# First down tile written straight to the sum, second added by VectorE, silu's table loaded early, second h made first

## Chip, cores and metric

The kernel runs on all 8 cores of one Trainium2 chip. Every core computes 256 of the 2048 output rows, and the cores do not talk to each other. The metric is device microseconds (us) of the slowest core.

## The reference

`x` is 2048 x 512. Two branches start from its layer norm, one attention head of width 128 and a gated feed-forward layer of inner width 1792 with int4 weights that have one scale per 128 inputs:

```python
xn = _layernorm(x)
q, k, v = split(xn @ Wqkv + bqkv)                     # 128 wide each
s = softmax(q @ k.T / sqrt(128)) @ v @ Wo + bo
g = silu((silu(xn @ Wg.T) * (xn @ Wu.T)) @ Wd.T)      # W[o, i] = q[o, i] * scale[o, i // 128]
x = x + s * g
```

## The kernel before

Everything is held transposed, with 256 own rows along the free dimension. Float32 values are split into two fp16 halves ("hi" and "lo"), so that TensorE multiplies fp16 only.

The feed-forward work is a list of **items**, `FFN_ITEMS`. An item is `(kind, tile, at)`. Kinds "g" and "u" are the gate and up products of inner tile `tile` (14 tiles of 128) over one group of 128 inputs `at` (0 to 3). Kind "y" is the down product: inner tile `tile` times output tile `at` (0 to 3). An item is two matmuls with 256 columns. Two items share one PSUM bank and are called a **pair**, numbered in the order of the list. Each item has to be *drained* from PSUM: multiplied by its scale and added up in SBUF. VectorE does multiply and add in one instruction (`accumulate`, L764). ScalarE can only multiply (`drain`, L529), and GpSimd adds what ScalarE wrote to the ring `y_part` (4 tiles): `add_gate_up` for gate and up items (L399), `add_y` for down items, one add of 128x1024 per tile into `ysum` (L385).

When the gate and up items of two tiles (2u, 2u+1) are complete, `silu(u)` on ScalarE (L544), `make_h(u)` on VectorE (L778), `h_hi(u)` on ScalarE (L550) and `h_lo(u)` on GpSimd (L391) make the input of the down items of these two tiles.

Each engine runs its own instructions in the written order, and semaphores link them. TensorE makes pairs 0 to 19 (gate and up of tiles 0 to 3, and down tiles 0 and 1) in between the projections and the attention: they are "early". Pairs 16 and 17 are down tile 0, pairs 18 and 19 down tile 1. The attention runs in 8 steps `kp`: scores (L1182), maximum (L1191), two exponentials on ScalarE (L609, L611), `p` lo on VectorE (L901), weighted values on TensorE (L1206, up to four steps behind). Then the main part begins (`u` from `MAIN` = 2): pairs 20 and up, in five rotating banks, so that a pair waits for the drain of the pair five before it. Pair 18 lies in bank 5, which `silu(1)` overwrites, so `silu(1)` waits for the drain of pair 18. In step 2 the pairs 20 to 27 are gate and up of tiles 4 and 5: ScalarE drains 20, 23, 24 and 27, VectorE drains 21, 22, 25 and 26. VectorE's `normalise_o` (L915, L918) divides the attention by its sums, after which TensorE turns it (`transpose_o`, L1218, placed behind pair 28) and ScalarE and VectorE split it (L626, L924). Pair 30 is the first down item of tile 2 and needs `h_lo(1)`. From step 3 on, a step has 8 gate/up pairs and 4 down pairs.

Names in the profile: `bank` is PSUM, `g`, `u` are the sums of gate and up, `h` is `h32` or its fp16 halves.

Of the kernel before, what the change touches and what calls it, by code (L numbers as in the profile page):

```python
# [31 lines left out]
HT = HID // P  # L32
# [83 lines left out]


def drained_by_vector(item):

    kind, tile, at = item  # L120
    if kind == "y":
        return tile >= OT - 2 or (tile > POOL_Y and at < 2)
    return 0 < at < (HT - 1 if tile in POOL_ADDS else HT)


def added_by_pool(item):

    kind, tile, at = item
    return kind != "y" and tile in POOL_ADDS and at == HT - 1


# [9 lines left out]
def build(nc, x, xT, wqkv, wo, columns, gate_up_q, down_q, outT):  # L141
    with ExitStack() as ctx:
# [67 lines left out]
        with ExitStack() as rows_scope:  # L210
# [22 lines left out]
            sum_inverted o_scaled o_transposed o_hi_ready o_lo_ready  # L233
            attn_product attn_stored last_h_lo_ready dve_small ysum_zeroed ffn_product dve_drained act_drained
            gu_added silu_done h_ready h_hi_ready h_lo_ready y_added final_silu final_scaled
# [40 lines left out]
        def early(pair):  # L276
            return FFN_ITEMS[2 * pair:2 * pair + 2]
# [31 lines left out]
        def _(pool):  # L309
# [11 lines left out]
            nc.gpsimd.memset(v16[:, 1, :, D:], 0.0).then_inc(s["v_ones_ready"], 1)  # L321
            nc.gpsimd.memset(ysum[:], 0.0).then_inc(s["ysum_zeroed"], 1)

# [54 lines left out]
            def add_y(tile):  # L378
                js = [j for j in range(HT) if not drained_by_vector(("y", tile, j))]
                pool.wait_ge(*drained(("y", tile, js[-1])))  # L380
                if tile == 0:
                    pool.wait_ge(s["ysum_zeroed"], 1)
                else:
                    pool.wait_ge(s["y_added"], tile)
                nc.gpsimd.tensor_tensor(ysum[:, js[0]:], ysum[:, js[0]:],  # L385
                                        y_part[:, tile % Y_RING, js[0]:], ALU.add
                                        ).then_inc(s["y_added"], 1)
# [41 lines left out]


            add_y(0)
            add_y(1)
            for u in range(MAIN, len(FFN_STEPS)):
                if u == MAIN:
                    add_gate_up(FIRST_Y)
                if u < PAIRS:
                    h_lo(u - 1)
                if u == MAIN:
                    add_gate_up(FIRST_Y + 1)
                for tile in (2 * u - 4, 2 * u - 3):  # L440
                    if u > MAIN and not drained_by_vector(("y", tile, HT - 1)):
                        add_y(tile)
# [12 lines left out]
        def _(act):  # L455
# [53 lines left out]
            def drain(item):  # L509
                kind, tile, at = item  # L510
                act.wait_ge(*produced(item))
                if kind == "y":
                    if tile >= Y_RING:
                        act.wait_ge(s["y_added"], tile - Y_RING + 1)
                    if tile in POOL_ADDS:
                        act.wait_ge(s["gu_added"], both_added(tile))
                    dst, scale = y_part[:, tile % Y_RING, at, :], down_dq[:, at, tile:tile + 1]
                elif added_by_pool(item):
                    if tile >= Y_RING:
                        act.wait_ge(s["y_added"], tile - Y_RING + 1)  # L520
                    dst, scale = ((y_part[:, tile % Y_RING, 0, :], gate_dq) if kind == "g" else
# [83 lines left out]
            for kp in range(KP):  # L605
                act.wait_ge(s["score_product"], kp + 1)
                if kp >= P_RING:
# [4 lines left out]
                                     ).then_inc(s["exp_done"], 1)  # L612
                if kp >= KP - 2:
                    drain_early(EARLY + kp - (KP - 2))
                if kp == 5:
# [3 lines left out]

            drain_early(AHEAD - 2)  # L620
            drain_early(AHEAD - 1)

# [29 lines left out]
            for u in range(MAIN, len(FFN_STEPS)):  # L652
                for n, item in enumerate(i for i in FFN_STEPS[u] if not drained_by_vector(i)):
                    if n == 2 and u < PAIRS:
                        silu(u - 1)
                    if n == 6 and u < PAIRS:
                        h_hi(u - 1)
# [27 lines left out]
        def _(dve):  # L685
# [64 lines left out]
            def accumulate(item):  # L750
                kind, tile, at = item
                dve.wait_ge(*produced(item))
                if kind == "y":
                    scale = down_dq[:, at, tile:tile + 1]
                    dst = ysum[:, at, :]
                    if drained_by_vector(("y", tile - 1, at)):
                        dve.wait_ge(*drained(("y", tile - 1, at)))
                    else:
                        dve.wait_ge(s["y_added"], tile)
                else:  # L760
# [20 lines left out]
            def accumulate_early(pair):  # L781
                for item in early(pair):
                    accumulate(item)

            def powers_of_two(of):
# [108 lines left out]
            for kp in range(KP):  # L894
                if kp < 2:
                    accumulate_early(13 + kp)
                if kp == KP - 3:
                    accumulate_early(EARLY - 1)
                dve.wait_ge(s["p_hi_ready"], kp + 1)
                dve.wait_ge(s["exp_done"], kp + 1)  # L900
# [8 lines left out]
                if kp == 6:  # L909
                    wo_lo()  # L910

            def normalise_o():
# [30 lines left out]
            for u in range(MAIN, len(FFN_STEPS)):  # L943
                for n, item in enumerate(i for i in FFN_STEPS[u] if drained_by_vector(i)):
                    if u == MAIN and n == 5:
                        normalise_o()
                    if n == (4 if u == MAIN else 3) and u < PAIRS:
                        make_h(u - 1)
                    if u == MAIN + 1 and n == 0:
# [357 lines left out]
```

## Time and profile before

| | |
|---|---|
| median of 3 runs | 117.17 us (117.13 to 117.46) |
| profiled execution, own time | 117.44 us |
| its span, slowest core (core 5) | 115.6 us |
| spans of the 8 cores | 114.3 to 115.6 us |
| busy share on core 5 | PE 84%, VectorE 77%, ScalarE 71%, GpSimd 60% |

The span runs from the first to the last instruction of a core; the time of a run is 1.8 us longer than the longest span in the profiled execution. PE is TensorE's matmuls, DVE is VectorE, ACT is ScalarE, POOL is GpSimd. In a timeline a row gives start, length, engine, line, operation, what it writes and reads, the count, and in brackets how long the engine stood idle before it and what released it. An operation's length contains a part in which the next one has already begun, so the distance from start to start is shorter than the length.

### The profile page before, as it was taken

The numbers are of one execution on the slowest core, as the hardware profiler recorded it, in microseconds if no ns is written. First come the engines' busy times: TensorE is split into PE (matmuls) and PEld (weight loads), VectorE is DVE, ScalarE is ACT, GpSimd is POOL, SyncE is SP. The second block draws the span as 40 slices with busy tenths as digits, with TensorE's granted clock in tenths as the row PEclk, the third lists the DMA queues.
The fourth block names the chain that finished last, engine by engine and source line by source line (L and its number), as shares of the span: only waits on it lengthen the run. The fifth ranks groups of instructions, "written<-read, shape, count | busy, mean of one in ns | idle before, by whom it ended". The sixth has DMA issues, their size and how long they took to land.

```text
span 115.6 us, 2751 instructions; the slowest of 8 cores (114.3 to 115.6 us)
## 1 busy us (share of the span) xinstructions
PE 97.5 (84%) x954; PEld 81.0 (70%) x954; DVE 88.6 (77%) x222; ACT 81.7 (71%) x169; POOL 69.4 (60%) x79
## 2 busy tenths in 40 slices
PE   6940799997899999999999998998999999986500
PEld 6940588896479579668978997976886777664300
DVE  0017899999798955849968776379789899899991
ACT  3000457687556657965999999996989898969740
POOL 7003559999918706208070001999099999999781
PEclk9998555899999999999999999999999999999995
DMA  1899999999999999999400000000000000000004
GB/s 43 186 274 264 301 364 229 227 223 207 160 162 164 180 178 179 186 164 174 90 10 0 6 0 0 0 6 3 0 0 0 6 3 0 0 0 0 9 28 153
DMA packets 6286, 12.07 MB, mean 104 GB/s; under 512 B 256, under 2 KB 2944, under 8 KB 6144
## 3 DMA queue, kind: packets, MB, share of 16 engines
q0 software_dynamic: 2224, 5.51, 30.1%
q1 hardware_dynamic: 3088, 5.24, 15.3%
q10 hardware_dynamic: 960, 1.14, 4.1%
q8 instruction: 8, 0.13, 0.4%
q14 instruction: 6, 0.05, 0.2%
HBM read 16.87 MB, written 0.52 MB: 150 GB/s over the span
## 4 chain that ended last, share of the span: by engine, by line
PE 48%; DVE 23%; ACT 9%; issue 8%; DMA 7%; POOL 1%; DVEq 0%; ACTq 0%; POOLq 0%
PE bank L1110 20%; PE bank L1045 7%; PE bank L1018 7%; DMA x_rows<-x 7%; DVE bn L698 6%; PE bank L982 5%; ACT y_part L529 4%; PE bank L1182 3%; DVE xnT L723 3%; DVE u L764 3%; DVE ysum L764 2%; PE bank L1206 2%; DVE g L764 1%; ACT g L529 1%; PE bank L1063 1%
## 5 line engine op out<-in xcount | busy, mean ns | idle before, releaser
L385 POOL TENSOR_TENSOR ysum<-ysum,y_part 128x1024 f32<-128x1024 f32 (+1 forms) x12 | 25.0, 2083 | 12.0 <-ACT y_part L529 11.0
L1110 PE MATMUL bank<-xnT,gate_up 128*128 128x256 f16 x224 | 30.5, 272 | 1.0 <-DVE u L764 0.7
L1110 PEld LDWEIGHTS bank<-xnT,gate_up 128*128 128x128 f16 x224 | 20.8, 97 | 5.8 <-DVE u L764 2.0
L764 DVE SCALAR_TENSOR_TENSOR g<-bank,gate_dq,g 128x256 f32<-128x256 f32 x37 | 17.7, 478 | 9.0 <-PE bank L1110 5.7
L529 ACT ACTIVATE y_part<-bank,down_dq 128x256 f32<-128x256 f32 x42 | 17.2, 484 | 2.2 <-PE bank L1110 2.2
L1110 PE MATMUL bank<-h,down 128*128 128x256 f16 x112 | 16.0, 272 | 2.1 <-DVE ysum L764 0.7
L764 DVE SCALAR_TENSOR_TENSOR u<-bank,up_dq,u 128x256 f32<-128x256 f32 x37 | 17.5, 474 | 0.0
L698 DVE BATCH_NORM_STATS2 bn<-x_rows 128x6 f32<-128x512 f32 x16 | 10.0, 675 | 8.4 <-DMA x_rows<-x 8.4
L982 PE MATMUL bank<-ident,x_rows 128*128 128x128 f32 x64 | 10.4, 311 | 6.0 <-POOL x_rows L326 5.2
L1110 PEld LDWEIGHTS bank<-h,down 128*128 128x128 f16 x112 | 10.3, 97 | 5.1 <-DVE ysum L764 1.6
L1018 PE MATMUL bank<-xnT,wqkv 128*128 128x256 f16 (+1 forms) x72 | 13.5, 344 | 0.5 <-DVE xnT L723 0.5
L982 PEld LDWEIGHTS bank<-ident,x_rows 128*128 128x128 f32 x64 | 8.6, 162 | 6.9 <-issue 6.2
L462 ACT ACTIVATE xnT<-bank 128x512 f16<-128x512 f32 x16 | 9.0, 595 | 5.3 <-PE bank L982 5.3
L1045 PE MATMUL bank<-wqkv,xnT 128*128 128x128 f16 x192 | 12.2, 219 | 0.0
L363 POOL TENSOR_TENSOR x_mul<-var_eps,minus_half 128x4 f32<-128x4 f32 (+1 forms) x5 | 4.5, 902 | 12.5 <-DVE minus_mean L713 12.5
L1045 PEld LDWEIGHTS bank<-wqkv,xnT 128*128 128x128 f16 x192 | 11.4, 98 | 0.5 <-DVE v L731 0.2
L723 DVE TENSOR_TENSOR xnT<-bank,xnT 128x512 f16<-128x512 f32 x16 | 10.2, 680 | 1.9 <-ACT xnT L462 1.9
L1018 PEld LDWEIGHTS bank<-xnT,wqkv 128*128 128x128 f16 x72 | 7.4, 105 | 5.4 <-DVE xnT L723 0.8
L353 POOL TENSOR_TENSOR k<-k 128x512 f16<-128x512 f32 (+1 forms) x5 | 4.8, 962 | 9.6 <-ACT k L494 9.6
L505 ACT ACTIVATE x_rows<-x_rows,x_add,x_mul 128x512 f32<-128x512 f32 x5 | 4.1, 811 | 8.3 <-POOL x_add L366 8.3
L989 PE MATMUL bank<-ones 128*128 128x128 f16 x100 | 8.3, 263 | 1.1 <-POOL ones_rows L311 1.1
L326 POOL TENSOR_SCALAR x_rows<-x_rows,x_mul,x_add 128x512 f32<-128x512 f32 x11 | 8.4, 777 | 0.5
(121 smaller groups left out, 179.0 us busy)
## 6 DMA issues: line engine op xcount, KB each, us to landing
x_rows<-x SPq DMA_DIRECT2D x3, 1024.0 KB, 19.6
gate_up<-gate_up_q POOLq DMA_DIRECT2D x1, 2560.0 KB, 32.2
down<-down_q POOLq DMA_DIRECT2D x1, 1792.0 KB, 33.8
x_rows<-x SPq DMA_DIRECT2D x2, 512.0 KB, 9.4
gate_up<-gate_up_q POOLq DMA_DIRECT2D x1, 1024.0 KB, 20.0
wqkv<-wqkv ACTq DMA_DIRECT2D x1, 768.0 KB, 10.0
x_res<-xT SPq DMA_DIRECT2D x1, 512.0 KB, 26.3
wo<-wo SPq DMA_DIRECT2D x1, 256.0 KB, 22.2
```

What stands on the lines that cost most here:

```text
L326: nc.gpsimd.tensor_scalar(x_rows[:, t, :], x_rows[:, t, :], x_mul[:, t:t + 1], x_add[:, t:t + 1], ALU.mult, ALU.add).then_inc(s["xn_ready" ...
L385: nc.gpsimd.tensor_tensor(ysum[:, js[0]:], ysum[:, js[0]:], y_part[:, tile % Y_RING, js[0]:], ALU.add).then_inc(s["y_added"], 1)
L462: nc.scalar.activation(xnT[:, 0, :, t * P:(t + 1) * P], xT_ps(t), ACT.Copy).then_inc(s["xn_hi_ready"], 1)
L529: nc.scalar.activation(dst, ffn_out(item), ACT.Copy, scale=scale).then_inc(s["act_drained"], 1)
L698: done = nc.vector.bn_stats(bn6[:, t, :], x_rows[:, t, :])
L723: nc.vector.tensor_tensor(xnT[:, 1, :, t * P:(t + 1) * P], xT_ps(t), xnT[:, 0, :, t * P:(t + 1) * P], ALU.subtract).then_inc(s["xn_lo_read ...
L764: nc.vector.scalar_tensor_tensor(dst, ffn_out(item), scale, dst, ALU.mult, ALU.add).then_inc(s["dve_drained"], 1)
L982: last = nc.tensor.transpose(bank[xT_at(t)][:, i * P:(i + 1) * P], x_rows[:, t, i * P:(i + 1) * P], ident[:])
L989: nc.tensor.matmul(o_ps[:, 0:P], ones16[:], ones16[:], start=True, stop=True)
L1018: last = nc.tensor.matmul(out, wqkv16[:, w, i, w0:w0 + D], xnT[:, a, i, rows], start=(i == 0 and (w, a) == (0, 0)), stop=(i == HT - 1 and ...
L1045: last = nc.tensor.matmul(v_ps[:, n * D:(n + 1) * D], xnT[:, a, i, t * P:(t + 1) * P], wqkv16[:, w, i, 2 * D:3 * D], start=(i == 0 and (a, ...
L1110: last = nc.tensor.matmul(ffn_out(item), w, moving, start=(part == 0), stop=(part == 1))
```

## The change

1. Down tile 0 is no longer written to `y_part` and added to a zeroed `ysum`. ScalarE writes its outputs 0 and 1 (pair 16) straight to `ysum`. VectorE writes outputs 2 and 3 (pair 17) with a multiply (`scale_early`), placed ahead of the last `p` lo.
2. Down tile 1 (pairs 18 and 19) is drained by VectorE with multiply and add, behind the last `p` lo. GpSimd's `add_y(0)` and `add_y(1)` and its memset of `ysum` go away, and `add_gate_up(4)` moves behind `h_lo(1)`.
3. ScalarE loads silu's table right behind the last exponential, by an activation on one column.
4. `silu(1)` moves ahead of ScalarE's first main drain (pair 20), `h_hi(1)` ahead of pair 23; `make_h(1)` moves ahead of VectorE's first main drain (pair 21), and `normalise_o` from behind the first item of pair 25 to ahead of it.

```diff
+def scaled_by_vector(item):
+    kind, tile, at = item
+    return kind == "y" and tile == 0 and at >= 2
...
     if kind == "y":
-        return tile >= OT - 2 or (tile > POOL_Y and at < 2)
+        return scaled_by_vector(item) or tile == 1 or tile >= OT - 2 or (tile > POOL_Y and at < 2)
...
-            nc.gpsimd.memset(ysum[:], 0.0).then_inc(s["ysum_zeroed"], 1)
...
-            add_y(0)
-            add_y(1)
             for u in range(MAIN, len(FFN_STEPS)):
-                if u == MAIN:
-                    add_gate_up(FIRST_Y)
                 if u < PAIRS:
                     h_lo(u - 1)
                 if u == MAIN:
+                    add_gate_up(FIRST_Y)
                     add_gate_up(FIRST_Y + 1)
...
-                    dst, scale = y_part[:, tile % Y_RING, at, :], down_dq[:, at, tile:tile + 1]
+                    dst = y_part[:, tile % Y_RING, at, :] if tile else ysum[:, at, :]
+                    scale = down_dq[:, at, tile:tile + 1]
...
-                if kp >= KP - 2:
-                    drain_early(EARLY + kp - (KP - 2))
+                if kp == KP - 2:
+                    drain_early(EARLY)
...
-            drain_early(AHEAD - 2)
-            drain_early(AHEAD - 1)
+            nc.scalar.activation(act_warm[:], ident[:, 0:1], ACT.Silu)
...
-                    if n == 2 and u < PAIRS:
+                    if n == (0 if u == MAIN else 2) and u < PAIRS:
                         silu(u - 1)
-                    if n == 6 and u < PAIRS:
+                    if n == (2 if u == MAIN else 6) and u < PAIRS:
                         h_hi(u - 1)
...
+            def scale_early(pair):
+                for item in early(pair):
+                    kind, tile, at = item
+                    dve.wait_ge(*produced(item))
+                    nc.vector.tensor_scalar(ysum[:, at, :], ffn_out(item), down_dq[:, at, tile:tile + 1], None,
+                                            ALU.mult).then_inc(s["dve_drained"], 1)
...
+                if kp == KP - 1:
+                    scale_early(EARLY + 1)
                 dve.wait_ge(s["p_hi_ready"], kp + 1)
...
+            accumulate_early(AHEAD - 2)
+            accumulate_early(AHEAD - 1)
...
-                    if u == MAIN and n == 5:
+                    if n == (0 if u == MAIN else 3) and u < PAIRS:
+                        make_h(u - 1)
+                    if u == MAIN and n == 4:
                         normalise_o()
-                    if n == (4 if u == MAIN else 3) and u < PAIRS:
-                        make_h(u - 1)
```

On ScalarE, the order from the last two exponentials on, before. The `y_part<-bank,down_dq` row is pairs 17, 18 and 19:

```order
L609 ACTIVATE p<-bank,exp_scale 128x512
L611 ACTIVATE bank<-bank,exp_scale 128x512
L529 ACTIVATE y_part<-bank,down_dq 128x256 x6
L529 ACTIVATE g<-bank,gate_dq 128x256
L529 ACTIVATE u<-bank,up_dq 128x256
L544 ACT_TABLE_LOAD
L544 ACTIVATE bank<-g 128x512
L529 ACTIVATE y_part<-bank,gate_dq 128x256
L529 ACTIVATE y_part<-bank,up_dq 128x256
L529 ACTIVATE g<-bank,gate_dq 128x256
L529 ACTIVATE u<-bank,up_dq 128x256
L550 ACTIVATE h<-h 128x512
```

The same place now:

```order
L620 ACTIVATE p<-bank,exp_scale 128x512
L622 ACTIVATE bank<-bank,exp_scale 128x512
L631 ACT_TABLE_LOAD
L631 ACTIVATE act_warm<-ident 128x1
L555 ACTIVATE bank<-g 128x512
L540 ACTIVATE g<-bank,gate_dq 128x256
L540 ACTIVATE u<-bank,up_dq 128x256
L561 ACTIVATE h<-h 128x512
L540 ACTIVATE y_part<-bank,gate_dq 128x256
L540 ACTIVATE y_part<-bank,up_dq 128x256
L540 ACTIVATE g<-bank,gate_dq 128x256
L540 ACTIVATE u<-bank,up_dq 128x256
```

Six drains are gone, the table load stands first, and `silu(1)` and `h_hi(1)` have moved up by two and by four drains.

On VectorE, from the split of `wo` to the normalised attention, before:

```order
L887 SCALAR_TENSOR_TENSOR wo<-wo,fit 128x512
L901 TENSOR_TENSOR p<-bank,p 128x512
L764 SCALAR_TENSOR_TENSOR g<-bank,gate_dq,g 128x256
L764 SCALAR_TENSOR_TENSOR u<-bank,up_dq,u 128x256
L764 SCALAR_TENSOR_TENSOR g<-bank,gate_dq,g 128x256
L764 SCALAR_TENSOR_TENSOR u<-bank,up_dq,u 128x256
L778 TENSOR_TENSOR h<-bank,u 128x512
L764 SCALAR_TENSOR_TENSOR g<-bank,gate_dq,g 128x256
L915 RECIPROCAL inv_sum<-bank 128x2
L918 TENSOR_SCALAR o_norm<-bank,inv_sum 128x128 x2
```

And now, where the four `ysum` additions are pairs 18 and 19:

```order
L905 SCALAR_TENSOR_TENSOR wo<-wo,fit 128x512
L800 TENSOR_SCALAR ysum<-bank,down_dq 128x256 x2
L921 TENSOR_TENSOR p<-bank,p 128x512
L774 SCALAR_TENSOR_TENSOR ysum<-bank,down_dq,ysum 128x256 x4
L788 TENSOR_TENSOR h<-bank,u 128x512
L774 SCALAR_TENSOR_TENSOR g<-bank,gate_dq,g 128x256
L774 SCALAR_TENSOR_TENSOR u<-bank,up_dq,u 128x256
L774 SCALAR_TENSOR_TENSOR g<-bank,gate_dq,g 128x256
L774 SCALAR_TENSOR_TENSOR u<-bank,up_dq,u 128x256
L938 RECIPROCAL inv_sum<-bank 128x2
L941 TENSOR_SCALAR o_norm<-bank,inv_sum 128x128 x2
```

Six instructions have come in, two of them ahead of the last `p` lo; `h` now stands ahead of the four drains of pairs 21 and 22, and the reciprocal ahead of pair 25.

On GpSimd, between `add_gate_up(2)` and the end of step 2, before and now:

```order
L391 TENSOR_TENSOR h<-h 128x512
L385 TENSOR_TENSOR ysum<-ysum,y_part 128x1024 x2
L399 TENSOR_TENSOR g<-g,y_part 128x256
L399 TENSOR_TENSOR u<-u,y_part 128x256
L391 TENSOR_TENSOR h<-h 128x512
L399 TENSOR_TENSOR g<-g,y_part 128x256
L399 TENSOR_TENSOR u<-u,y_part 128x256
```

```order
L404 TENSOR_TENSOR h<-h 128x512 x2
L412 TENSOR_TENSOR g<-g,y_part 128x256
L412 TENSOR_TENSOR u<-u,y_part 128x256
L412 TENSOR_TENSOR g<-g,y_part 128x256
L412 TENSOR_TENSOR u<-u,y_part 128x256
```

The two 128x1024 additions are gone, and the lo halves of the first and the second `h` follow each other. TensorE's order is not changed.

## Rows read from the trace of the kernel before

**Rows 1.** TensorE's timeline, core 5: start us, us, engine, line, operation.

```profile
70.74 0.85 PE L1206 MATMUL bank<-v,p 128*128 128x129 f16 x12
71.97 0.60 PE L1110 MATMUL bank<-h,down 128*128 128x256 f16 x4 [0.39 <-ACT y_part L529]
...
74.65 3.22 PE L1110 MATMUL bank<-xnT,gate_up 128*128 128x256 f16 x28
78.57 0.44 PE L1218 MATMUL bank<-ident,o_norm 128*128 128x128 f32 x2 [0.70 <-DVE o_norm L918]
78.84 0.60 PE L1110 MATMUL bank<-xnT,gate_up 128*128 128x256 f16 x4
79.47 0.60 PE L1110 MATMUL bank<-h,down 128*128 128x256 f16 x4
...
89.83 1.03 PE L1110 MATMUL bank<-xnT,gate_up 128*128 128x256 f16 x8 [0.23 <-DVE u L764]
...
95.83 1.03 PE L1110 MATMUL bank<-xnT,gate_up 128*128 128x256 f16 x8 [0.23 <-DVE u L764]
```

**Rows 2.** Chain that ended last, core 5, from 72 to 80 us.

```profile
74.35 1.13 issue
...
77.31 0.48 DVE g L764
```

**Rows 3.** ScalarE's timeline, core 5.

```profile
49.41 0.20 ACT L592 ACTIVATE act_warm<-ident 128x1 f32<-128x1 f32 x1
...
71.03 2.41 ACT L529 ACTIVATE y_part<-bank,down_dq 128x256 f32<-128x256 f32 x6
...
74.19 1.28 ACT L544 ACT_TABLE_LOAD   x1
75.48 0.60 ACT L544 ACTIVATE bank<-g 128x512 f32<-128x512 f32 x1
76.02 0.46 ACT L529 ACTIVATE y_part<-bank,gate_dq 128x256 f32<-128x256 f32 x1
...
76.73 0.47 ACT L529 ACTIVATE g<-bank,gate_dq 128x256 f32<-128x256 f32 x1
...
77.44 0.64 ACT L550 ACTIVATE h<-h 128x512 f16<-128x512 f32 x1
```

**Rows 4.** VectorE's timeline, core 5.

```profile
69.22 0.69 DVE L901 TENSOR_TENSOR p<-bank,p 128x512 f16<-128x512 f32 x1 [0.84 <-ACT bank L611]
69.83 0.74 DVE L887 SCALAR_TENSOR_TENSOR wo<-wo,fit 128x512 f16<-128x512 f32 x1
71.22 0.69 DVE L901 TENSOR_TENSOR p<-bank,p 128x512 f16<-128x512 f32 x1 [0.65 <-ACT bank L611]
74.17 0.48 DVE L764 SCALAR_TENSOR_TENSOR g<-bank,gate_dq,g 128x256 f32<-128x256 f32 x1 [2.25 <-ACT u L529]
...
76.12 0.69 DVE L778 TENSOR_TENSOR h<-bank,u 128x512 f32<-128x512 f32 x1
...
77.71 0.16 DVE L915 RECIPROCAL inv_sum<-bank 128x2 f32<-128x2 f32 x1
77.90 0.61 DVE L918 TENSOR_SCALAR o_norm<-bank,inv_sum 128x128 f32<-128x128 f32 x2
```

**Rows 5.** GpSimd's timeline, core 5.

```profile
1.83 0.99 POOL L322 MEMSET ysum<- 128x1024 f32 x1
10.35 0.72 POOL L363 TENSOR_TENSOR x_mul<-var_eps,minus_half 128x2 f32<-128x2 f32 x1 [7.53 <-DVE minus_mean L713]
...
71.95 4.86 POOL L385 TENSOR_TENSOR ysum<-ysum,y_part 128x1024 f32<-128x1024 f32 x2 [10.97 <-ACT y_part L529]
...
78.17 1.16 POOL L391 TENSOR_TENSOR h<-h 128x512 f16<-128x512 f32 x1
...
80.12 0.73 POOL L399 TENSOR_TENSOR u<-u,y_part 128x256 f32<-128x256 f32 x1
...
84.73 4.85 POOL L385 TENSOR_TENSOR ysum<-ysum,y_part 128x1024 f32<-128x1024 f32 x2
```

**Rows 6.** Busy time by stretch, core 5; the column PEclk is the granted clock.

```profile
core 5: us, PE busy (x) PEld busy (x) DVE busy (x) ACT busy (x) POOL busy (x), PEclk, DMA share, GB/s
71.00:78.60 7.60, 6.52 (x76) 5.64 (x73) 4.34 (x11) 7.57 (x18) 6.51 (x5) 1.00 0.01 2
86.60:92.60 6.00, 5.70 (x50) 4.53 (x50) 5.48 (x13) 5.57 (x15) 5.86 (x4) 1.00 0.01 3
```

**Rows 7.** TensorE's timeline, core 0: where it waits for the normalised attention.

```profile
77.26 0.44 PE L1218 MATMUL bank<-ident,o_norm 128*128 128x128 f32 x2 [0.70 <-DVE o_norm L918]
```

More of the change, by code:

```diff
@@ L129, in added_by_pool, with y_adds @@
     return kind != "y" and tile in POOL_ADDS and at == HT - 1
+FIRST_ADDED = 2
+def y_adds(tile):
+    return tile - FIRST_ADDED + 1
 def both_added(tile):
@@ L233, in build @@
             sum_inverted o_scaled o_transposed o_hi_ready o_lo_ready
-            attn_product attn_stored last_h_lo_ready dve_small ysum_zeroed ffn_product dve_drained act_drained
+            attn_product attn_stored last_h_lo_ready dve_small ffn_product dve_drained act_drained
             gu_added silu_done h_ready h_hi_ready h_lo_ready y_added final_silu final_scaled
@@ L380, in add_y @@
                 pool.wait_ge(*drained(("y", tile, js[-1])))
-                if tile == 0:
-                    pool.wait_ge(s["ysum_zeroed"], 1)
+                if tile == FIRST_ADDED:
+                    pool.wait_ge(*drained(("y", tile - 1, HT - 1)))
                 else:
-                    pool.wait_ge(s["y_added"], tile)
+                    pool.wait_ge(s["y_added"], y_adds(tile - 1))
                 nc.gpsimd.tensor_tensor(ysum[:, js[0]:], ysum[:, js[0]:],
@@ L512, in drain @@
                 if kind == "y":
-                    if tile >= Y_RING:
-                        act.wait_ge(s["y_added"], tile - Y_RING + 1)
+                    if tile - Y_RING >= FIRST_ADDED:
+                        act.wait_ge(s["y_added"], y_adds(tile - Y_RING))
                     if tile in POOL_ADDS:
                         act.wait_ge(s["gu_added"], both_added(tile))
-                    dst, scale = y_part[:, tile % Y_RING, at, :], down_dq[:, at, tile:tile + 1]
+                    dst = y_part[:, tile % Y_RING, at, :] if tile else ysum[:, at, :]
+                    scale = down_dq[:, at, tile:tile + 1]
                 elif added_by_pool(item):
-                    if tile >= Y_RING:
-                        act.wait_ge(s["y_added"], tile - Y_RING + 1)
+                    if tile - Y_RING >= FIRST_ADDED:
+                        act.wait_ge(s["y_added"], y_adds(tile - Y_RING))
                     dst, scale = ((y_part[:, tile % Y_RING, 0, :], gate_dq) if kind == "g" else
@@ L755, in accumulate @@
                     dst = ysum[:, at, :]
-                    if drained_by_vector(("y", tile - 1, at)):
+                    if tile == 1 or drained_by_vector(("y", tile - 1, at)):
                         dve.wait_ge(*drained(("y", tile - 1, at)))
                     else:
-                        dve.wait_ge(s["y_added"], tile)
+                        dve.wait_ge(s["y_added"], y_adds(tile - 1))
                 else:
```

## The prediction

> **What bounds the kernel now.** I started with the chain that ended last and looked for stretches in which TensorE isn't what it runs through. Between 71 and 78.6 us it runs through ScalarE, almost without a break. The reader should see there the table load, of which the chain shows 1.13 us as "issue", and at its end VectorE's drain at 77.31 [rows 2]. The busy times of that stretch say the same: ScalarE works 7.57 of 7.60 us, TensorE 6.52, VectorE 4.34, at a granted clock of 1.00 (the upper level, 2.4 GHz) [rows 6]. So ScalarE is full, and VectorE has room.
>
> TensorE's timeline shows what that costs it [rows 1]. A matmul of 256 columns takes 0.109 us from start to start: 28 of them are 3.22 us long and 4 are 0.60, which leaves 2.62 for 24. So four take 0.44, and 0.16 of each row's length is a tail beside which the next matmul already runs. The weighted values from 70.74 are over at 71.43 by this (0.85 less 0.16). TensorE stands still three times:
> - from 71.43 to 71.97, 0.54 us: pair 19 waits for the drain of pair 17, which ScalarE does only after the last exponential;
> - from 77.71 (74.65 plus 28 x 0.109) to 78.57, 0.86 us: `transpose_o` waits for the normalised attention;
> - from 79.28 (78.84 plus 0.44) to 79.47, 0.19 us: pair 30 waits for `h_lo(1)`, which GpSimd ends at 79.33 [rows 5].
>
> Together 1.59 us. Behind 79.47 the main steps repeat every 6.00 us (89.83 and 95.83), each with a short wait for VectorE [rows 1]; the change touches nothing in them. Core 0 shows the same wait of 0.70 us [rows 7], so what is gained here is gained on every core.
>
> **The change, part by part.** All times are of core 5. VectorE's spacings are 0.39 us for a 128x256 drain (the step from 77.31 to 77.71 is one) [rows 2, 4], 0.61 for a 128x512 subtraction (69.22 to 69.83), which I also take for `make_h`, and 0.66 for the split of `wo` (its length 0.74 less the 0.08 by which the subtraction's length exceeds its spacing) [rows 4]. ScalarE's are 0.355 for a drain (two from 76.02 to 76.73), 0.54 for silu (75.48 to 76.02) and about the same for `h_hi` [rows 3].
>
> *Pair 17 on VectorE.* The multiply of 128x256 from PSUM doesn't occur before. From below it is bounded by two 128x128 multiplies (0.61 us in length together, `o_norm`), from above by the drain, which does more on as many elements; that is 0.26 to 0.39 each, and I take 0.39, as the width is the drain's [rows 4]. VectorE is free at 70.49 (69.83 plus 0.66), so the two run at 70.49 and 70.88 and end at 71.36 with the drain's length of 0.48. With 0.14 us until TensorE starts (an estimate on the late side: from `o_norm`'s end at 78.51 to 78.57 it is 0.06 [rows 1, 4]), pair 19 starts at 71.50 instead of 71.97: **0.47 us** of the first wait. The last `p` lo moves from 71.22 to 71.28. It is needed for the weighted values at about 73.5, so this costs nothing; without that cover it would cost 0.06.
>
> *Pairs 18 and 19 on VectorE.* They run at 71.89, 72.28, 72.68 and 73.07 (four at 0.39) in the 2.25 us in which VectorE stood idle before 74.17 [rows 4]. Pair 18 is drained at 72.76, and VectorE is free again at 73.46.
>
> *Table load and silu(1).* ScalarE ends the exponentials at 71.03 [rows 3]. The load takes 1.28 and the one-column activation 0.20, which ends at about 72.55. `silu(1)` must wait for pair 18 anyway, until about 72.86, so the load costs nothing; it has 0.3 us to spare. `silu(1)` ends at 73.46 instead of 76.08.
> Before, silu started 0.01 us after the load had ended (74.19 plus 1.28, then 75.48) [rows 3]. The Trainium skill, "ScalarE: Activation LUTs", section "What ACT_TABLE_LOAD costs", says that behind each load of some 1283 ns a drain of some 1380 ns follows. The trace agrees with its first figure (1.28 us) and shows nothing of the second; what such a pause would do is the first rival below.
>
> *make_h(1) first.* It starts at 73.52 (before 76.12) and VectorE goes on at 74.13. Pairs 21 and 22 (four at 0.39, TensorE has made them by 74.8) run at 74.13, 74.52, 74.92 and 75.31. The reciprocal starts at 75.70 instead of 77.71, and `o_norm` ends at 76.50 (0.80 from the reciprocal's start, as before).
>
> *TensorE then.* With 0.47 us from the first wait, pairs 22 to 28 start at 74.18 and end at 77.24. `o_norm` has been there for 0.7 us, so `transpose_o` starts at 77.24 instead of 78.57: 1.33 us earlier, that is the 0.47 and the whole **0.86** of the second wait. The banks: pair 28 needs pair 23 from ScalarE. `h_hi(1)` runs at 74.28 to 74.81, then 23 at 75.29 (TensorE makes it only by 75.2), 24 at 76.00, 27 at 77.03: each ahead of the pair that waits for it.
>
> *h_lo(1).* GpSimd has no additions of 4.86 us in front [rows 5], so it starts at about 75.0 and ends at 76.2, long before pair 30. The third wait goes as well: **0.19**. Pair 30 starts at 77.95 instead of 79.47.
>
> *What is late next.* VectorE drains pairs 25 and 26 at 76.58 (it waits for ScalarE's g of pair 24 at 76.47), 76.97, 77.37, 77.76, and ends at 78.24. Pair 31 needs that with 0.14 us at 78.38, and TensorE gets to it at 78.39. This is the tightest place: from here on each tenth by which VectorE or ScalarE is late costs a tenth. The next is `silu(2)`. It waited for GpSimd's `add_gate_up(5)`, which ended at 80.85 [rows 5]. Now ScalarE ends pair 27 at 77.88, GpSimd adds from 77.95 to 79.36: `silu(2)` comes 1.49 us earlier, as much as TensorE, and everything behind it (h, the additions that GpSimd does from 84.73) moves with it.
>
> *At no cost or gain.* The memset of `ysum` (0.99 us at 1.83) goes away in front of 7.53 us of idle GpSimd [rows 5]. ScalarE's two drains of pair 16 only write elsewhere.
>
> **Sum:** 0.47 + 0.86 + 0.19 = 1.52 us. The steps of 6.00 us begin earlier by this and are as long as before, so it reaches the end. From the profiled execution's 117.44 us that leaves 115.92. That execution was 0.27 above the median of 117.17, which leaves 115.65; I forecast **115.7**.
>
> **Rivals.**
> 1. *A pause behind the table load.* If ScalarE stood idle as long again behind the load (1.28 us; the order of before shows nothing of it), silu(1) would start at about 73.85, 1.0 us later. `make_h(1)` now stands ahead of VectorE's drains, so pair 26 would be drained at about 79.2 and pair 31 start at 79.3 instead of 79.90 (79.47 plus 0.44): a gain of 0.6, **116.5**. Against it speak the 0.01 us between load and silu [rows 3]. Chance 5%. The page of the Trainium skill named above has such a pause; with its 1.38 us the same path gives 116.6.
> 2. *Partly given back.* Two chains come out within 0.1 us of TensorE's need (pair 31, `silu(2)`). Handovers that I took at 0.05 to 0.14 us could add up to some 0.3 to 0.7 us, which gives **116.0 to 116.4**. Chance 12%.
> 3. *Given back in the steps, no change.* GpSimd works 5.86 of 6.00 us in a step [rows 6]. Were it GpSimd that sets the pace, the end would follow its additions from 84.73, not TensorE's start. If they did not move, the end would stay at **117.2**. But they wait for `h_hi(2)`, which moves by 1.5. Chance 5%.
> 4. *VectorE becomes the bound, slower.* It gets six more instructions ahead of the normalised attention. `o_norm` comes at 76.50 by my sum, before it came at 78.51. If the ten instructions from pair 17 to pair 22 at 0.39 each took as long as the 0.74 of a 128x512 one [rows 4], it would be 3.5 us later, at 80.0, **1.5 us slower, 118.7**. It decides from 2.0 us late on, that is 0.59 us for each of the ten. Nothing in the rows makes a drain that slow; they were 0.48 long beside a busy GpSimd. Chance 4%.
>
> **How the numbers follow.** The forecast gets 74%, with its own range of 115.5 to 115.9 (the 0.07 us that is left of the three waits, and some 0.15 either way between executions, since the three runs of before lie between 117.13 and 117.46). Bounds from the unknown costs: the multiply at 0.26 would let pair 19 start 0.08 earlier, and no more than 1.59 can be gained up to here, 115.6. The range of **115.2 to 116.4** takes in rival 2 and leaves out 1, 3 and 4, 14% together. About 0.3% (0.35 us) is what a measurement of this kernel can tell from no change. Faster: the forecast, rivals 1 and 2 = 0.91, less 0.01 for a part of rival 2 that falls under the bound: 0.90. Same: rival 3, 0.06. Slower: 0.04.
>
> **What the profile after would show.** One table load at about 71 us and none later; silu(1) at 72.9; no idle VectorE between 71.3 and 75; the reciprocal two microseconds earlier; TensorE without a break from 71.5 until past 82; GpSimd's two `h` ahead of its additions; steps still 6.00 us apart. I would be wrong if TensorE showed a new wait at pair 31 or at `transpose_o`, if `silu(1)` started later than 73, or if the distance of the steps grew.

## The result and the profile after

The changed kernel takes 0.9847 of the time before, with a 95% interval of 0.9818 to 0.9875: 115.59 and 115.72 us against a median of 117.31. The ratio stands for 1.8 us less (1.5 to 2.1), the plain distance of the two medians for 1.65; 1.5 were forecast. The comparison leaves out two of its four executions, in which cores of one die ran at a lower clock. Run once more beside other kernels it came to 0.9844 (0.9788 to 0.9900).

The slowest core is now core 7, with a span of 113.9 us (before core 5, 115.6). From 32 us up to 70.7 us the two traces lie within 0.02 us of each other (70.74 in [rows 1], 70.75 here), so their times can be compared directly.

TensorE's timeline, after (start us, length us, engine, line, operation); it answers to [rows 1]:

```profile
70.75 0.85 PE L1229 MATMUL bank<-v,p 128*128 128x129 f16 x12
71.47 0.60 PE L1133 MATMUL bank<-h,down 128*128 128x256 f16 x4
...
74.15 3.22 PE L1133 MATMUL bank<-xnT,gate_up 128*128 128x256 f16 x28
77.21 0.38 PE L1241 MATMUL bank<-ident,o_norm 128*128 128x128 f32 x2
77.43 0.60 PE L1133 MATMUL bank<-xnT,gate_up 128*128 128x256 f16 x4
77.86 0.60 PE L1133 MATMUL bank<-h,down 128*128 128x256 f16 x4
78.34 1.03 PE L1133 MATMUL bank<-xnT,gate_up 128*128 128x256 f16 x8
...
88.27 1.03 PE L1133 MATMUL bank<-xnT,gate_up 128*128 128x256 f16 x8 [0.23 <-DVE u L774]
...
94.27 1.03 PE L1133 MATMUL bank<-xnT,gate_up 128*128 128x256 f16 x8 [0.23 <-DVE u L774]
```

The rows no longer end in a wait for ScalarE or for `o_norm`. Pair 19 starts at 71.47, the transposes at 77.21, pair 30 at 77.86, and the steps are 6.00 us apart as before.

ScalarE's timeline, after, answers to [rows 3]:

```profile
70.48 0.65 ACT L622 ACTIVATE bank<-bank,exp_scale 128x512 f32<-128x512 f32 x1
71.15 1.28 ACT L631 ACT_TABLE_LOAD   x1
72.44 0.20 ACT L631 ACTIVATE act_warm<-ident 128x1 f32<-128x1 f32 x1
72.87 0.60 ACT L555 ACTIVATE bank<-g 128x512 f32<-128x512 f32 x1 [0.23 <-DVE ysum L774]
...
79.44 0.60 ACT L555 ACTIVATE bank<-g 128x512 f32<-128x512 f32 x1 [0.53 <-POOL u L412]
```

The load is over 0.3 us before VectorE has drained pair 18 (72.43 against 72.76), and the one-column activation 0.12 us before. silu(1) waits for pair 18 alone.

VectorE's timeline, after, answers to [rows 4]:

```profile
70.50 0.87 DVE L800 TENSOR_SCALAR ysum<-bank,down_dq 128x256 f32<-128x256 f32 x2
71.29 0.68 DVE L921 TENSOR_TENSOR p<-bank,p 128x512 f16<-128x512 f32 x1
71.89 1.65 DVE L774 SCALAR_TENSOR_TENSOR ysum<-bank,down_dq,ysum 128x256 f32<-128x256 f32 x4
73.50 0.69 DVE L788 TENSOR_TENSOR h<-bank,u 128x512 f32<-128x512 f32 x1
...
75.68 0.16 DVE L938 RECIPROCAL inv_sum<-bank 128x2 f32<-128x2 f32 x1
75.87 0.61 DVE L941 TENSOR_SCALAR o_norm<-bank,inv_sum 128x128 f32<-128x128 f32 x2
76.53 0.48 DVE L774 SCALAR_TENSOR_TENSOR g<-bank,gate_dq,g 128x256 f32<-128x256 f32 x1
```

The idle 2.25 us of [rows 4] are full. The multiply of pair 17, which before didn't show, costs what a drain costs (0.87 for two is 0.39 apart).

GpSimd's timeline, after, answers to [rows 5]: `h_lo(1)` and, behind the two adds of tile 4 that are left out here, the two adds of tile 5.

```profile
74.94 1.16 POOL L404 TENSOR_TENSOR h<-h 128x512 f16<-128x512 f32 x1 [13.95 <-ACT h L561]
...
77.94 0.72 POOL L412 TENSOR_TENSOR g<-g,y_part 128x256 f32<-128x256 f32 x1 [0.48 <-ACT y_part L540]
78.63 0.72 POOL L412 TENSOR_TENSOR u<-u,y_part 128x256 f32<-128x256 f32 x1
```

At the end of the program VectorE makes the last ten additions to `ysum`. First before, then after:

```profile
107.29 4.17 DVE L764 SCALAR_TENSOR_TENSOR ysum<-bank,down_dq,ysum 128x256 f32<-128x256 f32 x10
```

```profile
105.73 4.00 DVE L774 SCALAR_TENSOR_TENSOR ysum<-bank,down_dq,ysum 128x256 f32<-128x256 f32 x10
```

They start 1.56 us earlier, which is the gain that came through from step 2. They also are 0.17 us shorter, which the prediction didn't have. 1.56 and 0.17 make the 1.7 us between the two spans.

### The profile page after: what moved, and what is told of

It is laid out like the page before. It is cut to its first block, busy times and chain, and to the rows that moved or that the text cites. A ratio compares the mean times of both kernels' runs of the same rounds, so it can differ in the third digit from the quotient of the medians.

```text
span 113.9 us, 2741 instructions; the slowest of 8 cores (112.7 to 113.9 us)
## 1 busy us (share of the span) xinstructions
PE 96.4 (85%) x954; PEld 80.4 (71%) x954; DVE 90.7 (80%) x228; ACT 79.9 (70%) x164; POOL 63.8 (56%) x76
## 4 chain that ended last, share of the span: by engine, by line
PE 50%; DVE 24%; DMA 9%; issue 8%; ACT 6%; DVEq 0%; ACTq 0%
PE bank L1133 20%; DMA wqkv<-wqkv 9%; PE bank L1068 7%; PE bank L1041 7%; DVE bn L708 5%; PE bank L1229 5%; PE bank L1205 4%; PE bank L1005 4%; DVE xnT L733 3%; DVE u L774 3%; DVE ysum L774 3%; ACT y_part L540 2%; DVE absmax L814 2%; DVE g L774 1%; PE bank L1086 1%
## 5 line engine op out<-in xcount | busy, mean ns | idle before, releaser
L398 POOL TENSOR_TENSOR ysum<-ysum,y_part 128x1024 f32<-128x1024 f32 (+1 forms) x10 | 20.3, 2030 | 0.9
L404 POOL TENSOR_TENSOR h<-h 128x512 f16<-128x512 f32 x6 | 6.9, 1156 | 16.7 <-ACT h L561 16.7
L540 ACT ACTIVATE y_part<-bank,down_dq 128x256 f32<-128x256 f32 x34 | 14.1, 482 | 2.0 <-PE bank L1133 2.0
L1041 PE MATMUL bank<-xnT,wqkv 128*128 128x256 f16 (+1 forms) x72 | 12.7, 326 | 1.5 <-POOL wqkv L354 1.0
L1041 PEld LDWEIGHTS bank<-xnT,wqkv 128*128 128x128 f16 x72 | 6.7, 98 | 6.1 <-POOL wqkv L354 1.2
```

Of the source, the lines that this page charges most:

```text
L398: nc.gpsimd.tensor_tensor(ysum[:, js[0]:], ysum[:, js[0]:], y_part[:, tile % Y_RING, js[0]:], ALU.add).then_inc(s["y_added"], 1)
L404: nc.gpsimd.tensor_tensor(h16[:, u % H_RING, 1], h32[:, u % 2], h16[:, u % H_RING, 0], ALU.subtract).then_inc(s["h_lo_ready"], 1)
L540: nc.scalar.activation(dst, ffn_out(item), ACT.Copy, scale=scale).then_inc(s["act_drained"], 1)
L1041: last = nc.tensor.matmul(out, wqkv16[:, w, i, w0:w0 + D], xnT[:, a, i, rows], start=(i == 0 and (w, a) == (0, 0)), stop=(i == HT - 1 and ...
```

## The experiments

What a variant does in step 2 is read from one distance: from the start of the weighted values ahead of pair 19 (70.75 after) to the start of pair 31 (78.34 after, 79.91 before). It doesn't depend on when a core began. Every variant keeps TensorE's order. For the last four only one time each can be used (the kernel before beside them: 117.60 us for the first three, 117.45 for the last), so their times tell nothing apart and only their traces are used. What a variant loses at pair 31 stays lost: the distance from the same weighted values to the last instruction, in the median of the 8 cores, is 44.91 us before, 43.16 in the changed kernel, 44.30 with the table at silu(1), 43.95 with the old order and 45.48 with the drains back.

| kernel | to pair 31, us | against changed | ratio to before (95%) |
|---|---|---|---|
| before | 9.17 | +1.58 | 1 |
| changed | 7.59 | | 0.9847 (0.9818 to 0.9875) |
| changed, again | 7.60 | +0.01 | 0.9844 (0.9788 to 0.9900) |
| table loaded at silu(1) | 8.72 | +1.13 | 0.9968 (0.9951 to 0.9985) |
| pause on ScalarE | 8.11 | +0.52 | 0.9870 (0.9805 to 0.9935) |
| old order of the second h | 8.38 | +0.79 | 0.9926 (0.9904 to 0.9947) |
| drains back, early table, new order | 9.74 | +2.15 | 1.0066 (1.0040 to 1.0092) |
| pair 17 on ScalarE | 8.48 | +0.89 | 0.9946 (0.9927 to 0.9966) |
| the same, two more instructions | 8.11 | +0.52 | 0.9869 (0.9823 to 0.9915) |
| pair 17 on ScalarE, again | 8.46 | +0.87 | one time, 117.01 us |
| the same, one instruction ahead | 8.10 | +0.51 | one time, 117.29 us |
| the same, one instruction behind | 8.53 | +0.94 | one time, 117.32 us |
| before, two instructions in the attention | 9.26 | +1.67 | one time, 117.42 us |

**The changed kernel again.**

> The changed kernel once more, unchanged, beside the two variants below: its ratio to the kernel before should come out at 0.985 to 0.988 again.

The ratio is 0.9844, just under the expected 0.985, with an interval (0.9788 to 0.9900) wider than that range, so it bears the first result out and no more. The distance is the same within 0.01 us.

**Table loaded at silu(1).**

```diff
-            nc.scalar.activation(act_warm[:], ident[:, 0:1], ACT.Silu)
```

> The changed kernel without the one-column activation, so that silu's table is loaded right in front of silu(1). Theory (the load is hidden only where it was put; VectorE's queue behind make_h(1) has no slack): silu(1) starts about 1.28 us later, near 74.1, pair 26 is drained near 79.4 and pair 31 starts near 79.6 instead of 78.34; the kernel loses 1.2 us against the changed one, about 116.7. Rival (the load runs ahead of the wait by itself, or silu(1) has slack): silu(1) stays at 72.9 and the time stays at about 115.5.

ScalarE's timeline of this variant, then TensorE's:

```profile
72.79 1.28 ACT L555 ACT_TABLE_LOAD   x1 [1.72 <-DVE ysum L772]
74.08 0.60 ACT L555 ACTIVATE bank<-g 128x512 f32<-128x512 f32 x1
```

```profile
70.69 0.85 PE L1227 MATMUL bank<-v,p 128*128 128x129 f16 x12
...
79.41 1.03 PE L1131 MATMUL bank<-xnT,gate_up 128*128 128x256 f16 x8 [0.16 <-DVE u L772]
```

The load doesn't run ahead: ScalarE stands idle for 1.72 us until pair 18 is drained and only then loads. Behind the load silu follows after 0.01 us, as in [rows 3], so there is no pause here either. silu(1) is 1.27 us later against the weighted values, pair 31 is 1.13 later. The theory holds, and 0.14 us of slack were left.

**A pause on ScalarE**, to see how much slack there is:

```diff
             nc.scalar.activation(act_warm[:], ident[:, 0:1], ACT.Silu)
+            for b in range(5):
+                nc.scalar.activation(pause[:, b, :], ident[:], ACT.Copy)
```

> The changed kernel with five copies of 128x128 on ScalarE (into a tile that nobody reads) between the table load and silu(1), about 1.25 us of work, of which 0.25 fit into the wait that is there. Theory (a queue without slack behind make_h(1)): silu(1) starts about 1.0 us later and pair 31 and the end come 0.9 to 1.0 us later, about 116.5. Rival (ScalarE has room here, as it waits for TensorE at pair 23): under 0.4 us.

ScalarE's timeline of this variant:

```profile
72.74 1.10 ACT L634 ACTIVATE pause<-ident 128x128 f32<-128x128 f32 x5
73.74 0.58 ACT L556 ACTIVATE bank<-g 128x512 f32<-128x512 f32 x1
```

The five copies took 1.00 us from the first start to silu(1), not 1.25. silu(1) starts at 73.74 where the weighted values began at 70.94: 0.68 us later than in the changed kernel. Pair 31 came 0.52 later. So my expected size was too large, but the coupling is the one expected: again all but 0.16 us goes through. The rival's slack of 0.6 us isn't there. The ratio alone couldn't tell the two (0.9870, with an interval from 0.9805 to 0.9935); the traces can, as the last instruction also comes 0.53 us later (43.69 against 43.16).

**Old order of the second h.** silu(1), h_hi(1), make_h(1), normalise_o and GpSimd's `add_gate_up(4)` stand where they stood before; drains and table are those of the changed kernel.

```diff
-                    if n == (0 if u == MAIN else 2) and u < PAIRS:
+                    if n == 2 and u < PAIRS:
                         silu(u - 1)
...
-                    if n == (0 if u == MAIN else 3) and u < PAIRS:
-                        make_h(u - 1)
-                    if u == MAIN and n == 4:
+                    if u == MAIN and n == 5:
                         normalise_o()
+                    if n == (4 if u == MAIN else 3) and u < PAIRS:
+                        make_h(u - 1)
```

> The changed kernel with the drains moved and the table early, but silu(1), h_hi(1), make_h(1), normalise_o and GpSimd's add_gate_up(4) in their places of before. Theory (the order is needed beside the moved drains): h_lo(1) ends near 78.8 behind add_gate_up(4), pair 30 starts near 78.9 instead of 77.86, a loss of about 1.0 us against the changed kernel, about 116.6. Rival (the moved drains alone bring the gain, the order nothing): 115.5.

TensorE's timeline of this variant:

```profile
77.68 0.44 PE L1242 MATMUL bank<-ident,o_norm 128*128 128x128 f32 x2 [0.43 <-DVE o_norm L942]
77.95 0.60 PE L1134 MATMUL bank<-xnT,gate_up 128*128 128x256 f16 x4
78.56 0.60 PE L1134 MATMUL bank<-h,down 128*128 128x256 f16 x4
```

0.79 us are lost, not 1.0. The wait for `o_norm` is back: the bracket says 0.43 us, and counted as the prediction counts its 0.86 (whose bracket says 0.70) it is 0.61. Pair 30 waits another 0.17 us for `h_lo(1)`, from 78.39 to 78.56. I had put pair 23 on ScalarE too late, and with it GpSimd's adds. With everything else in place, the order is half of the gain in step 2.

**Drains back, early table, new order.** This is the kernel before with the early table load and the new order on ScalarE and VectorE. Pairs 16 to 19 stay with ScalarE and GpSimd.

```diff
+            nc.scalar.activation(act_warm[:], ident[:, 0:1], ACT.Silu)
             drain_early(AHEAD - 2)
             drain_early(AHEAD - 1)
...
-                    if n == 2 and u < PAIRS:
+                    if n == (0 if u == MAIN else 2) and u < PAIRS:
                         silu(u - 1)
-                    if n == 6 and u < PAIRS:
+                    if n == (2 if u == MAIN else 6) and u < PAIRS:
                         h_hi(u - 1)
...
-                    if u == MAIN and n == 5:
+                    if n == (0 if u == MAIN else 3) and u < PAIRS:
+                        make_h(u - 1)
+                    if u == MAIN and n == 4:
                         normalise_o()
-                    if n == (4 if u == MAIN else 3) and u < PAIRS:
-                        make_h(u - 1)
```

> The kernel before with the table loaded early (behind pair 17) and the new order on ScalarE and VectorE, but pairs 16 to 19 drained by ScalarE and added by GpSimd as before. Theory (ScalarE is full from 71 to 77, so moving work about on it frees nothing): silu(1) starts near 74.7, transpose_o near 78.4 and pair 30 near 79.9; 117.2 to 117.8, no gain. Rival (the early table load or the order is what gains): under 116.5.

VectorE's timeline of this variant:

```profile
71.15 0.69 DVE L902 TENSOR_TENSOR p<-bank,p 128x512 f16<-128x512 f32 x1 [0.65 <-ACT bank L611]
75.31 0.69 DVE L779 TENSOR_TENSOR h<-bank,u 128x512 f32<-128x512 f32 x1 [3.46 <-ACT bank L544]
```

VectorE now idles 3.46 us, with everything queued behind `make_h(1)`, which waits for a silu that stands behind six drains and the load. It is 0.57 us worse than before in step 2, and 0.66% slower in all, a little more than I expected. So the early load and the new order together gain nothing by themselves; each of them alone without the drains wasn't tried. They need ScalarE freed of the drains of tile 1.

**Pair 17 on ScalarE.** One part of the change undone: pair 17 is drained by ScalarE behind the last exponential, straight to `ysum`.

```diff
-    return kind == "y" and tile == 0 and at >= 2
+    return False
...
-                if kp == KP - 2:
-                    drain_early(EARLY)
+                if kp >= KP - 2:
+                    drain_early(EARLY + kp - (KP - 2))
...
-                if kp == KP - 1:
-                    scale_early(EARLY + 1)
```

> The changed kernel with pair 17 drained by ScalarE straight to ysum behind the last exponential, not by VectorE. Theory: pair 19 starts at 71.97 again (0.5 us lost on TensorE) and ScalarE's load, silu(1) and everything behind are about 0.45 us later; loss of 0.45 us, about 116.0. Rival (the first wait of TensorE is made up for before pair 31, as ScalarE or VectorE set the time there): loss under 0.15 us.

Pair 19 starts 0.5 us later, as expected, and the wait is the one of [rows 1]. But pair 31 is 0.89 us later, not 0.45. VectorE's timeline shows why:

```profile
76.14 0.61 DVE L939 TENSOR_SCALAR o_norm<-bank,inv_sum 128x128 f32<-128x128 f32 x2
77.27 0.48 DVE L774 SCALAR_TENSOR_TENSOR g<-bank,gate_dq,g 128x256 f32<-128x256 f32 x1 [0.52 <-ACT u L540]
```

The drain of pair 25's g starts 0.52 us after `o_norm` has ended. It needs ScalarE's g of pair 24:

```profile
76.32 0.48 ACT L540 ACTIVATE g<-bank,gate_dq 128x256 f32<-128x256 f32 x1
76.68 0.48 ACT L540 ACTIVATE u<-bank,up_dq 128x256 f32<-128x256 f32 x1
```

That was done at 76.80, and TensorE had made pair 25 by 76.4. The releaser in brackets is inferred, and the u that it names isn't what the instruction waits for: the wait for ScalarE's g ends at 76.83, and the drain starts 0.44 us behind that. All 8 cores show the same 0.51 to 0.52 us. Neither theory had this.

**Is it the place in the program?** The same kernel with two multiplies that concern nobody, where the two of pair 17 stood:

```diff
+                if kp == KP - 1:
+                    for b in range(2):
+                        nc.vector.tensor_scalar(pause[:, b, :], wo32[:, 0:OWN], 1.0, None, ALU.mult)
```

> Pair 17 on ScalarE as in the run before (which lost 1.1 us against the changed kernel instead of 0.45: VectorE stood idle 0.52 us ahead of pair 25 although ScalarE had drained pair 24's g and TensorE had made pair 25), but with two 128x256 multiplies on VectorE in the place of the two scaled drains, from and to tiles that concern nobody. If the idle 0.52 us hangs on where the instruction stands in VectorE's program, it goes away and 116.0 comes out. If it hangs on the time at which ScalarE or GpSimd work there, it stays: 116.6.

VectorE's timeline of this variant, then ScalarE's:

```profile
76.58 0.61 DVE L943 TENSOR_SCALAR o_norm<-bank,inv_sum 128x128 f32<-128x128 f32 x2
77.33 0.48 DVE L775 SCALAR_TENSOR_TENSOR g<-bank,gate_dq,g 128x256 f32<-128x256 f32 x1
```

```profile
76.75 0.47 ACT L541 ACTIVATE g<-bank,gate_dq 128x256 f32<-128x256 f32 x1
```

The idle half microsecond is gone. The drain starts 0.11 us after ScalarE's g of pair 24 has ended (77.22), which is what it waits for. Against the weighted values ScalarE's g comes as late as in the variant before (5.72 us in both), so ScalarE was not what had changed. Pair 31 is 0.52 later than in the changed kernel (0.45 expected), and the ratio is that of the pause. Two instructions of no use made the kernel faster, by 0.37 us at pair 31 and by 0.39 at the last instruction (44.05 and 43.66 us from the weighted values), which is 0.3%. The two ratios lie 0.8% apart, with intervals that don't touch, but they were measured beside different executions of the kernel before (medians 117.33 and 117.86 us); the medians of the two variants themselves, 116.74 and 116.42 us, are 0.3% apart as the traces are. Nothing in the traces accounts for more.

**Ahead of it or behind it.** Three kernels told whether it is the number of instructions ahead of the place or something else. The first is unchanged:

> Pair 17 on ScalarE once more, unchanged. If the idle 0.52 us of VectorE ahead of pair 25 is fixed by the program, all 8 cores show it again; if it was an accident of one execution, it is gone.

The second has one instruction more ahead of the drains of pairs 18 and 19:

```diff
+            nc.vector.tensor_scalar(pause[:, 0, :], wo32[:, 0:1], 1.0, None, ALU.mult)
             accumulate_early(AHEAD - 2)
```

> The same with one multiply of 128x1 more on VectorE behind the last p lo, ahead of pair 18 (0.1 us, in time that is free). If the idle time belongs to a place in VectorE's program, it moves to another instruction or vanishes there; if to the work that ScalarE and GpSimd do then, it stays at 0.5 us.

The third has the same instruction behind the late drain, after pair 25's second item:

```diff
                         accumulate(item)
+                        if u == MAIN and n == 5:
+                            nc.vector.tensor_scalar(pause[:, 0, :], wo32[:, 0:1], 1.0, None, ALU.mult)
```

> The same with that multiply behind pair 25 instead. Nothing ahead of the late instruction is changed, so by the place in the program the idle 0.5 us stays where it was; by chance or by the program's length it changes.

VectorE's timelines of the three, in this order:

```profile
76.71 0.61 DVE L939 TENSOR_SCALAR o_norm<-bank,inv_sum 128x128 f32<-128x128 f32 x2
77.82 0.48 DVE L774 SCALAR_TENSOR_TENSOR g<-bank,gate_dq,g 128x256 f32<-128x256 f32 x1 [0.50 <-ACT u L540]
```

```profile
77.34 0.61 DVE L941 TENSOR_SCALAR o_norm<-bank,inv_sum 128x128 f32<-128x128 f32 x2
78.10 0.48 DVE L775 SCALAR_TENSOR_TENSOR g<-bank,gate_dq,g 128x256 f32<-128x256 f32 x1
```

```profile
76.95 0.61 DVE L940 TENSOR_SCALAR o_norm<-bank,inv_sum 128x128 f32<-128x128 f32 x2
78.07 0.48 DVE L775 SCALAR_TENSOR_TENSOR g<-bank,gate_dq,g 128x256 f32<-128x256 f32 x1 [0.51 <-ACT u L541]
```

One instruction ahead and the wait is gone; the same instruction behind and it stays. It is back in a second execution of the unchanged variant, on every core. So the half microsecond hangs on the place of the instruction in VectorE's program, not on the work or on the multiply of pair 17. Counted from 0 over all of VectorE's records in the trace, waits included, the late one is the 187th in all three traces that have it. It starts 0.42 to 0.44 us after the record ahead of it, which is the wait for ScalarE's g; in the variant with one instruction ahead the same drain starts 0.07 us after that wait.

**The kernel before, two instructions more.** The ten additions at the end were 0.17 us longer before (4.17) and in the variant with the drains back (4.15) than in all kernels built on the changed one (4.00). There the late record is the 315th, 128 behind the 187th. Two instructions in the attention, behind the last `p` lo, move it:

```diff
+                if kp == KP - 1:
+                    for b in range(2):
+                        nc.vector.tensor_scalar(pause[:, b, :], wo32[:, 0:1], 1.0, None, ALU.mult)
```

> The kernel before with two multiplies of 128x1 more on VectorE behind the last p lo, in its idle 2.25 us. In the profile of before, VectorE's fifth addition of the last ten starts 0.17 us late, and that instruction is the 315th record of VectorE's program; the late one with pair 17 on ScalarE is the 187th, 128 ahead of it. If the lateness belongs to the place in the program, the last ten additions lose the 0.17 us here (4.00 us long, not 4.17), with the rest of the trace unchanged; if to the work at that time, they stay 4.17 us long.

VectorE's timeline of this variant:

```profile
78.73 0.48 DVE L765 SCALAR_TENSOR_TENSOR g<-bank,gate_dq,g 128x256 f32<-128x256 f32 x1
79.28 0.48 DVE L765 SCALAR_TENSOR_TENSOR u<-bank,up_dq,u 128x256 f32<-128x256 f32 x1
...
107.28 4.16 DVE L765 SCALAR_TENSOR_TENSOR ysum<-bank,down_dq,ysum 128x256 f32<-128x256 f32 x10
```

I expected 4.00 and the additions stayed at 4.16: two places are too few to bring the late record out of a row of ten. But the late one is now the fourth of the ten instead of the fifth, and again it is the 315th record. And a second one has appeared at the 187th, in the middle of drains that depend on nothing new (0.55 us from start to start, where 0.39 is usual). The 0.09 us by which pair 31 is later fit to it. So the 187th record is late in four traces of three kernels and the 315th in those of three, 128 records apart. Each time the record ahead of the late one is a wait that is already over, and the 8 cores of a trace agree within 0.01 us.

Not every such place costs. In the changed kernel the 187th record is the second half of `o_norm`, and its start isn't late; the 315th is a wait in front of which VectorE is still at work. In the variants with one instruction ahead and one behind, the 315th stands directly behind a wait, as the late ones do, and starts 0.23 us after it, with no idle time. So which of these places cost, and what happens there, isn't settled. The Trainium skill, "Runtime: NRT & Kernel Launch", section "Instruction fetch mechanics", says that an engine's instructions are refilled in blocks of 256 while it runs, and that the crossing is mostly hidden. Here the places lie 128 apart, and the late starts are up to 0.44 us behind the record ahead. No run here shows the loading itself, so loading remains a candidate.

## Why the prediction was right

It forecast 115.7 us, and 115.59 and 115.72 were measured. Its steps, in its order:

**The first wait.** Pair 19 starts at 71.47, forecast 71.50: 0.50 us instead of 0.47. The multiply, for which only bounds were to be had, takes the upper one (0.39 us from start to start). Taken back alone it returns the wait, and pair 31 loses more than that: 0.89 us with the late instruction, 0.52 without it.

**Table load and silu(1).** silu(1) starts at 72.87 (forecast 72.86) and doesn't wait for the load. The load itself starts at 71.15, not at the 71.03 that I read as the end of the exponentials: at 71.03 a drain had begun while the last exponential was still running, and the load begins only 0.02 us behind its end (70.48 plus 0.65). So silu(1) had 0.23 us to spare, not 0.3. The variant that loads at silu(1) prices the load at 1.13 us for pair 31, since everything behind `make_h(1)` passes it on. Without this part the change would have gained 0.3% instead of 1.5%.

**make_h(1) first and the second wait.** make_h(1) at 73.50 (73.52), the reciprocal at 75.68 (75.70), `o_norm` over at 76.48 (76.50), the transposes at 77.21 (77.24). The 0.86 us are gone. The old order brings 0.61 of them back.

**The third wait.** Pair 30 starts at 77.86, forecast 77.95. The transposes took 0.22 us (77.21 to 77.43), where I had taken the 0.27 of [rows 1]. `h_lo(1)` was over at 76.10, forecast 76.2. What the end of GpSimd's two large additions is worth by itself, no run separates from the rest.

**What is late next.** I called pair 31 the tightest place, with nothing to spare. It starts at 78.34 (forecast 78.38), 0.04 behind the end of pair 30's matmuls. But VectorE could be late a little further back: in the variants with the load at silu(1) and with the pause, 0.14 and 0.16 us were swallowed. That fits the drain of pair 25, which waits for ScalarE's g: it starts at 76.53, and make_h(1) could have ended some 0.13 us later without moving it.

silu(2) starts at 79.44 and the forecast 1.49 us earlier than before holds. Its cause doesn't. I had GpSimd wait for ScalarE's end of pair 27; in fact it waited for VectorE's g of pair 26 (over at 77.80), with the same time to 0.01 us.

**The sum.** This is where a size was off. Of 1.52 us forecast, 1.56 came by step 2: 0.03 more in the first wait, 0.05 more in the transposes, 0.04 less at pair 31. The steps then stayed 6.00. The term "as long as before, so it reaches the end" missed 0.17 us: the ten additions of the tail contained a late instruction before and don't any more. 1.73 us of span is what the trace shows, and the ratio says 1.8 (1.5 to 2.1).

**The rivals.** A pause behind the load (rival 1) isn't there: silu follows a load after 0.01 us in the variant that has it on the path. The Trainium skill, "ScalarE: Activation LUTs", section "What ACT_TABLE_LOAD costs", adds a drain of some 1380 ns to each load of some 1283 ns. Behind the load it would have put the activation at 73.8 instead of 72.44. It isn't seen in any of these traces, ahead of the load neither: the load starts 0.02 us behind the last exponential. This rival was also priced some 0.15 us too low: by its own terms pair 31 comes 0.14 us behind 79.24, at 79.38, which is a gain of 0.52 and 116.65 us instead of 116.5. Nothing hangs on it. Rival 2 (partly given back) would have shown as pair 31 later than 78.4. Rival 3 would have kept GpSimd's additions in place, but those of 84.73 start at 83.23 now, and silu(2) moved by the full amount. Rival 4 wanted VectorE's instructions at 0.59 us; the ten took 0.39 each.

**What I expected wrongly of the experiments.** Five copies took 0.20 us each, not 0.25. The old order cost 0.79 us, not 1.0. Pair 17 on ScalarE cost 0.89 against 0.45, of which 0.37 is the late instruction. No version that would beat the changed kernel came out of the runs; larger moves (a further drain off ScalarE in step 2) weren't tried.

## What to carry to other kernels

When one engine is full in a stretch and another has a gap there, count the gap and move into it what the full one does first; here moving six drains, a table load and the order of the second h paid in full only together. All three gained 1.5%, without the early load it was 0.3%, without the order 0.7%, and load and order without the drains were 0.7% slower than before. Bring a table load forward with an activation of one column, to the place where its engine would wait anyway, because the load didn't run ahead of that wait by itself (ScalarE idle for 1.72 us, then 1.28 of load). And before a few tenths of a microsecond are put down to an edit, look at whether the same instruction is late on all cores for no visible reason: here one instruction more ahead of it took 0.36 us away at pair 31.

## What the runs showed of the hardware that was unexpected

- In VectorE's program the 187th record (counted from 0, waits included) in four traces, and the 315th in three, start 0.42 to 0.44 us after the finished wait ahead of them, on all 8 cores. One instruction more ahead took the one at the 187th away. The 315th isn't late in two other traces where it also stands behind a wait (0.23 us), so the rule behind it is open.
- An automatic table load stands behind the wait of the activation that needs it: 1.72 us idle, then the load of 1.28 us. Nothing follows the load but the activation, after 0.01 us. A load also doesn't start while the operation ahead of it runs, as a drain does: 0.02 us behind the last exponential, where the drain began 0.08 us before its end.
- The releaser that a row names in brackets is inferred. In the variant with pair 17 on ScalarE it named a `u` that the waiting instruction doesn't need, and the true cause was none of its semaphores.
